# First residual of a sandwich block: ScalarE shifts x, VectorE scales w and adds

**Trace summary.** How to read it: one execution, slowest core, us unless ns; L and a number is a source line. 1 busy time by engine, 2 the same in 40 slices (tenths; PEclk the granted TensorE clock), 3 DMA queues, 4 the chain that set the end, 5 groups by cost and what they waited for, 6 DMA issues and landing times.

```text
span 2398.2 us, 37418 instructions; the slowest of 8 cores (2364.1 to 2398.2 us)
## 1 busy us (share of the span) xinstructions
PE 2011.6 (84%) x13210; PEld 872.1 (36%) x13456; DVE 1568.6 (65%) x3082; ACT 1221.6 (51%) x1453; POOL 671.3 (28%) x740
## 2 busy tenths in 40 slices
PE   2626798998989799898989989898998989898947
PEld 1213343443434344343433434343443434343413
DVE  2424667675776767577677767666776857767554
ACT  3311663736554373755636374654736274663733
POOL 0432315041151504114050503215050411405021
PEclk9758999999999999899999999999999999999978
DMA  9895565555558665555666755665567656575231
GB/s 229 287 312 146 145 178 161 135 153 149 172 152 202 148 137 158 154 165 146 170 179 145 206 131 155 156 185 134 144 201 155 173 151 161 147 159 168 83 95 61
DMA packets 302754, 388.96 MB, mean 162 GB/s; under 512 B 215792, under 2 KB 215920, under 8 KB 298992
## 3 DMA queue, kind: packets, MB, share of 16 engines
q1 hardware_dynamic: 285296, 323.64, 51.3%
q10 hardware_dynamic: 17280, 62.92, 8.7%
HBM read 292.11 MB, written 44.04 MB: 140 GB/s over the span
## 4 chain that ended last, share of the span: by engine, by line
PE 56%; DMA 11%; ACT 10%; DVE 9%; POOL 8%; issue 4%; SPq 2%; ACTq 0%; DVEq 0%; POOLq 0%
PE pj L595 10%; PE pj L618 9%; PE pj L571 9%; PE av L550 7%; PE pj L639 6%; POOL yb L1175 5%; DMA h2T<-ht 5%; ACT oa L1040 4%; DMA aT<-ao 4%; ACT P L984 3%; PE sA L532 3%; PE sB L532 3%; PE sA L504 3%; PE sA L470 2%; PE sB L470 2%
## 5 line engine op out<-in xcount | busy, mean ns | idle before, releaser
L1141 POOL TENSOR_TENSOR small<-small 128x1 f32<-128x1 f32 x128 | 81.6, 641 | 1165.0 <-DVE small L737 1165.0
L984 ACT ACTIVATE P<-sB,small 128x1024 bf16<-128x1024 f32 (+1 forms) x304 | 324.6, 1068 | 152.6 <-PE sB L532 151.7
L984 ACT ACTIVATE P<-sA,small 128x1024 bf16<-128x1024 f32 (+2 forms) x304 | 311.2, 1024 | 110.6 <-PE sA L532 103.6
L571 PE MATMUL pj<-xk,ring 128*128 128x512 bf16 x981 | 249.2, 395 | 69.9 <-DVE xk L863 58.3
L595 PE MATMUL pj<-ring,xr 128*128 128x512 bf16 x976 | 257.3, 396 | 54.8 <-DVE xr L863 50.1
L504 PE MATMUL sB<-hfm,ring 128*128 128x512 bf16 x935 | 229.4, 398 | 36.1 <-DVE P L788 34.8
L550 PE MATMUL av<-vx,P 128*128 128x65 bf16 x4480 | 188.0, 198 | 81.4 <-DVE P L814 80.6
L1040 ACT ACTIVATE oa<-h2T,small 128x512 f32<-128x512 bf16 x256 | 175.6, 718 | 142.7 <-DMA h2T<-ht 112.1
L1011 ACT ACTIVATE yb<-yb,small 128x1024 f32<-128x1024 f32 x64 | 75.9, 1233 | 333.0 <-POOL small L1153 333.0
L618 PE MATMUL pj<-res,kact 128*128 128x512 bf16 x962 | 239.1, 379 | 3.3
L504 PE MATMUL sA<-hfm,ring 128*128 128x512 bf16 x952 | 216.5, 379 | 26.5 <-DVE P L788 26.1
(11 more groups left out here) (81 smaller groups left out, 2934.9 us busy)
## 6 DMA issues: line engine op xcount, KB each, us to landing
xs<-x SPq DMA_DIRECT2D x94, 512.0 KB, 4.5
ring<-wk_bf SPq DMA_DIRECT2D x64, 512.0 KB, 5.9
ring<-wr_bf SPq DMA_DIRECT2D x64, 512.0 KB, 5.3
out<-yb SPq DMA_DIRECT2D x64, 512.0 KB, 4.8
ring<-wk_bf ACTq DMA_DIRECT2D x60, 512.0 KB, 6.5
oa<-x SPq DMA_DIRECT2D x34, 512.0 KB, 8.2
ring<-wv_bf SPq DMA_DIRECT2D x30, 512.0 KB, 6.4
ring<-wq_bf SPq DMA_DIRECT2D x30, 512.0 KB, 7.2
```

Source lines behind the costliest of these rows:

```text
L571: m = e.matmul(pj[dk % 2][:, :], t[:, o:o + 128], xk[:, BS * ci:BS * (ci + 1)], start=ci == 0, stop=ci == 7)
L984: e.activation(out=view(buf, BS * s + qlo, [[2560, 2], [1, BS - qlo]]), in_=view(sS[i % 2], qlo, [[BS, 2], [1, BS - qlo]]), func=AF.Exp, s ...
```

**Timings so far.**

| what | value |
|---|---|
| time, median of 3 runs | 2405.63 us (2399.11 to 2546.62) |
| profiled execution: its own time / span of its slowest core | 2400.64 us / 2398.2 us |
| PE busy, share of the span | 2011.6 us, 84% |
| DVE (VectorE) | 1568.6 us, 65% |
| ACT (ScalarE) | 1221.6 us, 51% |
| POOL (GpSimd) | 671.3 us, 28% |
| chain that ended last | PE 56%, DMA 11%, ACT 10%, DVE 9%, POOL 8% |
| of it, line L1175 (POOL `add_x`) | 5% |

**Reference program.**

```python
def _layernorm(x, axis=-1, eps=1e-5):
    m = jnp.mean(x, axis=axis, keepdims=True)
    v = jnp.var(x, axis=axis, keepdims=True)
    return (x - m) / jnp.sqrt(v + eps)
...
    x = L0_attn_hidden_state            # (32, 2048, 1024) float32
    # attn: q, k, v projections, rope, banded attention (window 512), output projection Wo
    x = x + _layernorm(_L0_attn_ref(_layernorm(x, axis=-1), ...), axis=-1)
    # ffn: token-shift mix, sigmoid(xr Wr) * (relu(xk Wk)^2 Wv)
    x = x + _layernorm(_L0_ffn_ref(_layernorm(x, axis=-1), ...), axis=-1)
    return x
```

**Modification.** ScalarE no longer normalizes w. It adds the norm's bias (minus mean times scale) to x, in x's own buffer. VectorE then makes y = w * scale + x with one `scalar_tensor_tensor` a tile, in its order: tiles 0 and 1 after the rope of the first k group, tiles 2 and 3 after that of the second q group, each pair just ahead of its `stats_y`. POOL's addition is gone, and POOL sums the rope products of the first k group ahead of `rstd_pair("y", it, 0)`. What waited for POOL's sum now waits for VectorE's (`v_y`).

```diff
+        def add_x(it, tj):                      # program_vector
+            stt, mv, rs, nm = lns["w", tj]
+            src = xs[tj] if tj < 2 else oa[tj % 2]
+            e.scalar_tensor_tensor(y[tj], y[tj], rs[:, :], src[:, :], ALU.mult, ALU.add)._wait_ge(
+                a_on, n_t(it, tj)).then_inc(v_y, 1)
...
         def stats_y(it, tj):
-            e.wait_ge(g_y, n_t(it, tj))
+            e.wait_ge(v_y, n_t(it, tj))
...
             rope(it + 1, 0, 1)
             if att:
+                add_x(it, 0)
+                add_x(it, 1)
                 stats_y(it, 0)
                 stats_y(it, 1)
             rope(it + 1, 1, 0)
             if att:
+                add_x(it, 2)
+                add_x(it, 3)
                 stats_y(it, 2)
                 stats_y(it, 3)
...
-        def norm_w(it, tj):                     # program_scalar
+        def shift_x(it, tj):
             stt, mv, rs, nm = lns["w", tj]
-            e.activation(out=y[tj], in_=y[tj], func=AF.Identity, scale=rs[:, :], bias=nm[:, :])._wait_ge(
+            if tj < 2:
+                e.wait_ge(d_x[tj], n_x(it, tj, True))
+            else:
+                e.wait_ge(d_x0[tj % 2], 16 * (it + 2))
+            src = xs[tj] if tj < 2 else oa[tj % 2]
+            e.activation(out=src[:, :], in_=src[:, :], func=AF.Identity, scale=1.0, bias=nm[:, :])._wait_ge(
                 g_nm["w"], n_p(it, tj)).then_inc(a_on, 1)
...
-        def add_x(it, tj):                      # program_gpsimd
-            ...
-            e.tensor_tensor(y[tj], y[tj], src[:, :], ALU.add)._wait_ge(a_on, n_t(it, tj)).then_inc(g_y, 1)
...
                 rstd_pair("w", it, 0)
-                add_x(it, 0)
                 rstd_pair("w", it, 1)
-                add_x(it, 1)
-                add_x(it, 2)
+            rope_sum(it + 1, 0, 1)
+            if att:
                 rstd_pair("y", it, 0)
-                add_x(it, 3)
-            rope_sum(it + 1, 0, 1)
-            if att:
                 rstd_pair("y", it, 1)
```

More of the change, by code:

```diff
@@ L117, in build_core @@
     v_mv = {k: sem("v_mv_" + k) for k in "xwyf"}
+    v_y = sem("v_y")
     v_ve = {k: sem("v_ve_" + k) for k in "xwyf"}
@@ L124, in build_core @@
     g_nm = {k: sem("g_nm_" + k) for k in "wyf"}
-    g_rope, g_y, g_col, g_cast = sem("g_rope"), sem("g_y"), sem("g_col"), sem("g_cast")
+    g_rope, g_col, g_cast = sem("g_rope"), sem("g_col"), sem("g_cast")
     two = lambda name: [sem("%s%d" % (name, i)) for i in range(2)]
@@ L326, in load_x @@
                 else:
-                    dm._wait_ge(g_y, n_t(b - 1, j))
+                    dm._wait_ge(v_y, n_t(b - 1, j))
             elif j >= 2:
@@ L332, in load_x @@
             elif b > 1:
-                dm._wait_ge(g_y, n_t(b - 2, j))
+                dm._wait_ge(v_y, n_t(b - 2, j))
             dm.then_inc(d_x[sl], 16)
@@ L1105, in program_scalar @@
             if att:
-                norm_w(it, 0)
-                norm_w(it, 1)
+                shift_x(it, 0)
+                shift_x(it, 1)
             load_weights(e, at(it, "q0"))
             if att:
-                norm_w(it, 2)
-                norm_w(it, 3)
+                shift_x(it, 2)
+                shift_x(it, 3)
                 norm_y(it, 0)
@@ L1167, in rope_sum @@
                     v_rope, n_rope(it, p, wi, 1, q2)).then_inc(g_rope, 1)
-        def add_x(it, tj):
[L1170 to L1174, removed]
-            e.tensor_tensor(y[tj], y[tj], src[:, :], ALU.add)._wait_ge(a_on, n_t(it, tj)).then_inc(g_y, 1)
         def carry(b):
@@ L1208, in program_gpsimd @@
                 rstd_pair("w", it, 0)
-                add_x(it, 0)
                 rstd_pair("w", it, 1)
-                add_x(it, 1)
-                add_x(it, 2)
-                rstd_pair("y", it, 0)
-                add_x(it, 3)
             rope_sum(it + 1, 0, 1)
             if att:
+                rstd_pair("y", it, 0)
                 rstd_pair("y", it, 1)
```

**Outcome.** Slower: a run takes 3.2% more time than it did.

The changed kernel takes 2476.72 us (median of 4 runs, 2473.78 to 2479.11), against 2402.37 us; the ratio is 1.0315, 95% interval 1.0289 to 1.0341. So it is about 76 us slower, where 46 us were forecast. Some executions of every kernel, one of the four of the kernel before among them, ran some per cent longer at a lower clock on one die: the ratios and the 76 us compare only the others, while a time given alone is the median of all runs.

The account below looks back on a forecast made before the run. VectorE, not POOL, was taken to be full between two attention parts; four additions there cost 5.2 us a block, of which 3 us reach the end, times 15 blocks about 46 us on some 2403: 2449 us, range 2428 to 2470.

Parts of the forecast that it names:

- 46 us were forecast: Whole kernel: predicted slowdown of about 46 us on some 2403 us, from 15 blocks with a next one.
- what POOL was worth: Stage between attention parts: without POOL's four 2.37 us additions a block, the scale of y would hardly come earlier.
- the price of an addition: VectorE, 1024 float32 columns: estimated 1.3 us each, from a plain addition's 1.22 us and the rope's 0.74 us for 512.
- 15 times 3 us: Feed-forward matmuls already wait 2.50 us for the mix, so about 3 us a block are passed on, in 15 blocks.
- VectorE's term: Stage between attention parts: four added VectorE operations at 1.3 us each, 5.2 us a block on its fullest engine.
- 2.4 had been forecast: Norm of y of tiles 0 and 1 and its transpose: shift by about 2.4 us.
- the slack behind the rope: TensorE's q and k groups end some 4.5 us later, but the v matmuls behind them have that slack.

**Why the prediction was wrong, and where it was right.**

**The main cause of the loss.** The change puts four additions of 1024 float32 columns a block on VectorE, which was already full in the stage between two attention parts (17.10 of 18.00 us busy in the block shown below). With the additions cut to 2 columns and moved away from POOL's sum, the kernel took 1.0007 of the time before; with all 1024 columns at that place it took 1.0195, and with all columns beside POOL's sum, as in the change, 1.0315. So about 47 us of the loss are VectorE's own work, and about 29 us come from two of the additions taking turns with POOL's rope sums.

**Right: what POOL was worth, and the price of an addition.** The forecast said that VectorE and not POOL bounds the stage, so that removing POOL's additions brings nothing. With VectorE's additions made almost empty and put out of POOL's way, the time was that of before within 0.3%, though POOL no longer added. But "not POOL" was misread as to how busy it was: in this stretch of the kernel before both were full, VectorE for 17.10 and POOL for 17.71 of 18.00 us. The row gives the busy time of PE, PE's weight loads, VectorE, ScalarE and POOL (in brackets the instructions), then PEclk, DMA share, GB/s:
```profile
1080.00:1098.00 18.00, 13.90 (x63) 5.96 (x63) 17.10 (x33) 7.12 (x6) 17.71 (x19) 1.00 0.57 126
```
The forecast's 1.3 us for an addition was 1.277 us where no POOL sum ran beside it. Its 15 times 3 us are 45, written as about 46.

**The step that failed: the additions were priced as if alone.** The forecast took 4 times 1.3 = 5.2 us a block. But the change also moved POOL's two sums of the first k group, 2.5 us of work, right beside the additions of tiles 0 and 1. The two took turns with the sums: 1.87 and 2.28 us instead of 1.28 each, and POOL's pair of sums 3.5 us instead of 2.5. Added up as the forecast did, VectorE's term was 6.7 us, not 5.2. The first norm of y, which starts the way on to the feed-forward part, shifted by 3.9 us, where 2.4 had been forecast; with the same additions ahead of the rope, free of the sum, it shifted by 2.25 us. So placed, the kernel took 2452.27 us (ratio 1.0195), close to the 2449 that were forecast.

The Trainium skill, on its page "SBUF — State Buffer", section "SBUF: two separate sides", says that VectorE and GpSimd share a pair of ports under an exclusive lock, which a VectorE operation with two inputs in SBUF takes against a GpSimd operation that reads SBUF, and that whichever starts first keeps it for the whole instruction while the other blocks. The traces agree: two additions of 2 columns took 2.03 us together beside POOL's sums, where 0.21 us each is their time away from them, and ended where the second sum ended. The forecast could have drawn this from the diff: the addition has y and x in SBUF, and the sum stands beside it in POOL's new order. In this stage the trace of before gave no warning, since what ran beside POOL there has one input in PSUM (the rope, 0.74 us) or one input in all (the statistics, 0.69 us). Near its start, outside the steady blocks, it did: a mask product on VectorE, both inputs in SBUF, started beside a POOL cast that ended at 178.87 us and took 1.30 us itself, against a median of 0.546 us over all mask products, shapes mixed:
```profile
176.98 1.89 POOL L1136 CAST res<-xr 128x2048 bf16<-128x2048 f32 x1 [0.67 <-DMA xr<-wv]
177.97 1.30 DVE L814 TENSOR_TENSOR P<-P,tri 128x768 bf16<-128x768 bf16 x1
...
L814 DVE TENSOR_TENSOR P<-P,tri x256: 279/546/1432, 88.0 to 2286.7; 128x1536 bf16<-128x1536 bf16 x96, 128x768 bf16<-128x768 bf16 x32
```

**A second step, hidden by the total: the slack behind the rope.** The forecast let 3 us a block reach the end, by the way of the norm of y, its transpose and the older rows (the shifted rows that ScalarE scales from it), and held a later end of the q and k projections and their rope harmless. Before the change the older rows did hold the first exponential, 2.5 us behind their first start; the chain of waits of the kernel before shows it, in the block of the row above:
```profile
1097.99 8.00 DMA h2T<-ht
...
1106.86 1.93 ACT oa L1040 x3
1108.79 2.00 ACT P L984 x2
```
After the change the older rows came 3.4 us later and the exponential 4.85 us: it now waited for POOL's sums. The exponential needs the last sum of q, and ten sums up to that one stand in POOL's order behind the scales of the second pair of y and run back to back, 12.3 us. In means of 15 blocks of core 3 these scales were ready 30.1 us after the block's first Wo bias addition before the change, the last sum of q ended at 42.4 us and the exponential started 1.6 us later; after the change the three stood at 36.4, 48.7 and 48.9 us. So the scales came 6.25 us later, almost all that VectorE had got to do, and only 1.6 us of it was slack. With only the additions of tiles 2 and 3 cut to 2 columns, which lie behind the first statistics of y, 20 us were won, so this way counted.

On a single core the loss without POOL's sum beside the additions was 4.0 us a block (141.68 against 137.67 us on core 3), not 3. That the kernel with the additions ahead of the rope came out near the forecast's 46 us anyway is in part luck: in the profiled executions the cores of before differ by 34 us (2364.1 to 2398.2 us), those of the kernel with the additions ahead of the rope only by 10 (2440.2 to 2450.2 us), and the metric is the slowest, so the slowest core lost 16 us less than the median core (2378 to 2446 us, medians of the dies). Why the cores of before differ more was not tried.

**A rival that fell: the buffers of x.** Only the additions from the first pair of x's buffers were slow, so the buffer could have been the reason. With POOL's sum moved to run beside the other pair, the slow addition went there (up to 2.29 us), and the first pair took 1.28 us. That kernel was not faster than the changed one (ratio 1.0348): POOL's sums for the first exponential began 0.6 us earlier, lost as much in waits between them and ended at 48.7 us, as in the changed kernel; its trace shows TensorE idle for 4 us before the third k group, and then slow in it.

**What to carry to other kernels.**

Before moving work to VectorE, look not only at how full it is in that stage, but at what GpSimd does at that moment: in these traces a VectorE addition with both inputs in SBUF and a GpSimd addition from SBUF took turns, and the wait was inside the durations, as a mean that is too long for its shape, and not idle time. Read one group by its minimum and maximum: 1274 to 2286 ns for one and the same shape was the whole hint. An order in which the additions met only a small POOL operation gave back 1.2% here. The rest of the loss stayed: POOL's additions had hidden behind VectorE's fixed order, and VectorE's had only 1.6 us a block of slack behind them.

**What the runs showed that was not expected.**

- The size of the VectorE operation hardly mattered for the wait: an addition of 2 columns took up to 1.30 us beside a 1.27 us sum, and 0.21 us alone.
- Sharing cost both sides: POOL's pair of sums grew from 2.5 to 3.48 us while the additions beside it grew from 2.5 to 4.08 us.
- TensorE fell behind where VectorE did. After a wait of 5.75 us its next 16 matmuls took 6.53 us instead of 3.62, at a granted clock of 0.54 against 1.00 some microseconds later. After the change this fell on a group that VectorE was not yet waiting for. Rows of the windows of that block (PE busy and count, further engines, PEclk, DMA share, GB/s):
```profile
1103.90:1110.40 6.50, 6.50 (x16) 2.18 (x16) 6.40 (x11) 2.23 (x2) 0.00 (x0) 0.54 0.83 222
1112.20:1119.10 6.90, 6.89 (x32) 3.14 (x33) 6.42 (x10) 2.32 (x2) 6.90 (x6) 1.00 0.78 166
```
